# Attention with query and key parts loaded by the pair and maxima one and a half pairs ahead, and a reordered recurrent layer

## The chip, the cores and the metric

The kernel runs on one core of a Trainium2 chip. The metric is the device time of one execution, in microseconds (us). The engines are named as in the profile: PE (TensorE), DVE (VectorE), ACT (ScalarE), POOL (GpSimd) and SP (SyncE, which here only issues DMAs). Each runs its own list of instructions in order and waits on semaphores that the others and the DMAs raise.

## The reference

A small language model tower of two layers over 8 sequences of 1024 tokens with 128 channels. The parts that the change touches:

```python
h = take(weight, x)                                    # embedding
h = h + rwkv(layernorm(h))                             # recurrent layer
h = h + nibble_ffn(layernorm(h))                       # writes past channel 127 only, so it returns its input
h = h + attention(layernorm(h)) @ w_out + b_out        # up to 5 levels, 8 heads of 16 channels
h = h + moe(layernorm(h))                              # 64 experts, top 2

# rwkv: x = x + Wo(sigmoid(xr Wr) * wkv(xk Wk, xv Wv));  h = layernorm(x)
#       x + sigmoid(fr Fr) * (square(relu(fk Fk)) Fv)

def attn_level(x):
    q, k, v = x @ w_qkv + b_qkv                        # 8 heads of 16
    attn = softmax(q k^T / sqrt(128))
    entropy = mean(-sum(attn * log(attn))) / log(1024)
    return attn @ v, entropy
def fractal(x, depth):
    out, entropy = attn_level(x)
    return out + (entropy < 0.8) * fractal(out, depth + 1)   # down to depth 4
```

For the inputs given, two of the five levels are computed: the kernel reads a flag and skips the others.

## The kernel before

It has three stages that follow one another: the recurrent layer (0 to about 526 us of the profile's time), the attention (level 0 from 526 to 1668 us, level 1 from 1686 to 2811 us) and the experts (to the end).

**Recurrent layer.** A software pipeline over the 8 sequences ("blocks" of 1024 tokens). One step works on three of them, in `step(f, b, e)` of every engine: the front of block f (normalize, project k, v and r, the wkv scans, multiply by Wo), the back of block b = f-1 (second normalization, the hidden layer of 512 channels in four blocks of 128, its value product) and the end of block e = f-2 (the last normalization ahead of the attention). PE, DVE, ACT and POOL each have their own order of these parts, and semaphores tie them. On DVE the order is `front_norm`, `end_attention`, `back_norm`, `front_args`, `back_mix`, `front_wkv`, `back_gate`, `emb_stats(f+1)`, `front_out`, `back_nibble(b)`. `front_norm` (L297) waits for POOL's `rstd_emb`; `back_gate` (L371) waits for `kv_done`, the last of the value blocks on PE. ACT's order puts `normalize` of block e ahead of `hB`, for which `back_mix` (L362) waits.

**Attention.** A level has 32 slots, each a pair of heads of one sequence; p = s % 4 is the pair's number in its sequence. Queries and keys are split into three bf16 parts (`ka`, `qa`; a ring of four pairs, `PAIRS = 4`), because the products of parts (3, 2 and 1 of them, `PRODUCTS`) are summed by one matmul over 96 rows. PE projects the parts, ACT and POOL split them, SP writes them to DRAM (`store_parts`, `parts_dram`) and reads them back in the layout of rows that the matmul needs (`load_parts`). For each slot the row maxima must be known ahead: PE computes raw scores in 16 units of four matmuls (L1314, `unit`), DVE reduces each to 32 maxima (L995), `join_groups` (L1002) and `split_max` (L1014 to L1021) turn them into three bf16 rows, PE transposes those (`turn_max`, use "m", L1321), DVE copies them (L1026) and SP sends them into rows of `qa` (`send_max`, L823). A slot has 16 steps; in step i PE does `scores_T(i+1)` (L1352), one unit for the pair two slots later, and `products(i)` (L1359), while ACT does the exponentials (L1241). Other work that shares the PSUM tile `misc` with the transposed maxima is put in steps by `uses_at` and `TM_AT`: projections for later sequences (x0, x1, qa, qb, t0 to t7), the outputs (o0, p1), the maxima (m). Each use of `misc` waits until the one before it has been copied away (`misc_free`). SP's slot issues `load_parts(s+3)`, `send_max(s+1)` and `store_parts` in this order; for p = 1 the load comes last.

```python
for h in range(2):
    load_head(r, t, h, qk_in[r][h])        # SP, L794: six transfers for each head
...
if i % TPB == 0:                           # PE, slot: before units 0 and 8
    pe.wait_ge(qk_in[r][i // TPB], fill(level, s + 2) * (16 * N_QK))
unit(r, i, (g + 2) * STEPS + i)
```

Each level has a prologue: the 16 units of pair 0, the 16 units of pair 1, and then slot 0.

Of the kernel before, what the change touches and what calls it, by code (L numbers as in the profile page):

```python
# [14 lines left out]
P = 128  # L15
# [29 lines left out]
def stage_rwkv(nc, io, H_tok, X_tok, scratch, ident, slot_x, pair_y):  # L45
    with ExitStack() as ctx:
# [27 lines left out]
        exponent = sb("exponent", [P, TPB])  # L74
# [13 lines left out]
        rs = [sb(f"rs{n}", [P, TPB]) for n in range(N_LN)]  # L88
        nmean = [sb(f"nmean{n}", [P, TPB]) for n in range(N_LN)]
        nb = [sb(f"nb{n}", [P, TPB]) for n in range(N_LN)]  # L90
        rs_ln1 = sb("rs_ln1", [P, TPB])
# [78 lines left out]
        with nc.Block() as block:  # L170
# [20 lines left out]
            def _(pool):  # L191
# [9 lines left out]
                def rstd_emb(f):  # L201
                    r, v = rs[LN_EMB], rs_ln1
# [4 lines left out]
                    pool.drain()  # L207
                    pool.tensor_tensor(v[:, :], v[:, :], r[:, :], ALU.mult)
                    pool.drain()
                    pool.tensor_scalar(v[:, :], v[:, :], LN_EPS, None, ALU.add)  # L210
                    pool.drain()
                    pool.tensor_tensor(v[:, :], v[:, :], exponent[:, :], ALU.pow)
                    pool.drain()
                    pool.tensor_tensor(v[:, :], v[:, :], r[:, :], ALU.mult)
                    pool.tensor_tensor(nb[LN_EMB][:, :], nmean[LN_EMB][:, :], r[:, :], ALU.mult).then_inc(rstd_ready[LN_EMB], 1)

                def rstd(n, count):
                    pool.wait_ge(var_ready[n], count)
                    pool.tensor_tensor(rs[n][:, :], veps[n][:, :], exponent[:, :], ALU.pow)
                    pool.drain()  # L220

                def step(f, b, e, emb_next=True):
                    if e is not None:
# [15 lines left out]
                    if b is not None:  # L239
                        rstd(LN_NIB, b + 1)  # L240
                        pool.tensor_tensor(nb[LN_NIB][:, :], nmean[LN_NIB][:, :], rs[LN_NIB][:, :], ALU.mult)
                        pool.tensor_scalar(rs[LN_NIB][:, :], rs[LN_NIB][:, :], 1.0, None,
                                           ALU.add).then_inc(rstd_ready[LN_NIB], 1)
                    if f is not None:

                        pool.tensor_tensor(emb_x2, emb_kept, x2, ALU.add).then_inc(sum_ready, 1)
# [14 lines left out]
            def _(dve):  # L261
# [23 lines left out]
                def ln_stats(n, tile):  # L285
# [7 lines left out]
                    dve.tensor_scalar(veps[n][:, :], mv[n][:, :, 1], LN_EPS, None, ALU.add).then_inc(var_ready[n], 1)  # L293
# [54 lines left out]
                def front_out(f):  # L348

                    dve.wait_ge(x1_ready, f + 1)  # L350
                    dve.wait_ge(wo_done, f + 1)
# [15 lines left out]
                def back_gate(b):  # L367
# [3 lines left out]
                    dve.tensor_tensor(rk[:, :], gateB[:, :], B0[:, :], ALU.mult).then_inc(rk_ready, 1)  # L371
# [18 lines left out]
                def step(f, b, e, emb_next=True):  # L390
                    if f is not None:
                        front_norm(f)
                    if e is not None:
                        end_attention(e)
                    if b is not None:
                        back_norm(b)
                    if f is not None:
# [3 lines left out]
                    if f is not None:  # L401
                        front_wkv(f)
                    if b is not None:
                        back_gate(b)
                    if f is not None:
                        if emb_next:
                            emb_stats(f + 1)
                        front_out(f)
                    if b is not None:
                        back_nibble(b)  # L410
# [11 lines left out]
            def _(act):  # L422
# [15 lines left out]
                def step(f, b, e):  # L438
# [10 lines left out]
                    if e is not None:  # L449
                        act.wait_ge(rstd_ready[LN_ATT], e + 1)  # L450
# [1653 lines left out]
```

## Time and profile before

| | us |
|---|---|
| median of 3 runs | 3380.48 (3376.95 to 3380.74) |
| the profiled execution | 3386.61 |
| its span, first to last instruction | 3384.8 |
| mean granted TensorE clock | 0.886 of full |
| PE busy | 2671.1 (79%) |
| DVE busy | 2341.4 (69%) |
| ACT busy | 1627.6 (48%) |
| POOL busy | 1260.7 (37%) |

The profile is of one execution of this table's second line, which is 6.1 us over the median. Busy times are of the whole span; what an engine waits for is read from the waits and the timelines in the section of rows. A timeline row gives the start in us, the busy time of the group, engine, line, operation, output and inputs, the count, and in brackets the idle time before it with what ended it.

### The profile page before, as it was taken

How to read it: one execution, taken by the hardware profiler on the slowest of the kernel's cores; microseconds unless marked ns; L12 is line 12 of the kernel's file. 1: busy time of each engine (PE TensorE's matmuls, PEld its weight loads, DVE VectorE, ACT ScalarE, POOL GpSimd, SP SyncE). 2: the span in 40 equal slices, each digit the busy share in tenths (PEclk: the TensorE clock that was granted, in tenths of full speed). 3: DMA queues.
4: the chain of work that ended last, by engine and by line, in shares of the span. 5: the costliest groups of instructions: out<-in, count | busy, mean ns of one | idle time of the engine just before them, and what ended most of it. 6: DMA issues, size and time to landing. Idle time of an engine off the chain costs nothing. (4 is left out here: it accounts for less than half of the span.)

```text
span 3384.8 us, 57908 instructions
## 1 busy us (share of the span) xinstructions
PE 2671.1 (79%) x17373; PEld 1244.5 (37%) x17373; DVE 2341.4 (69%) x4505; ACT 1627.6 (48%) x2841; POOL 1260.7 (37%) x1940
## 2 busy tenths in 40 slices
PE   2767664999999999999779999999999995553461
PEld 1333321344444444444314444444444442332230
DVE  5888855777777777777367777777777762886224
ACT  2535341456565666565516565666656563331110
POOL 4344413324342433343124333333333321455562
PEclk8878785899999999999959999999999997776675
DMA  1500001011010110110010011010110100000436
GB/s 48 187 6 12 6 0 44 20 50 37 30 48 32 37 45 24 47 39 21 3 57 30 30 48 36 33 48 24 45 39 20 52 8 7 23 11 9 109 93 166
DMA packets 138047, 137.40 MB, mean 41 GB/s; under 512 B 39611, under 2 KB 104153, under 8 KB 137728
## 3 DMA queue, kind: packets, MB, share of 16 engines
q1 hardware_dynamic: 127488, 122.28, 11.2%
q0 software_dynamic: 10240, 11.25, 1.2%
q8 instruction: 154, 2.52, 0.3%
q14 instruction: 165, 1.35, 0.1%
HBM read 79.44 MB, written 63.05 MB: 42 GB/s over the span
## 5 line engine op out<-in xcount | busy, mean ns | idle before, releaser
L1241 ACT ACTIVATE s_pt<-s_scoreT 128x512 f32<-128x512 f32 x2048 | 1110.9, 596 | 760.2 <-PE s_scoreT L1352 607.6
L995 DVE TENSOR_REDUCE s_mg<-s_score 128x32 f32<-128x1024 f32 x1024 | 1242.7, 1222 | 263.7 <-PE s_score L1314 233.9
L1359 PE MATMUL s_psV<-s_pt,s_v_aug 128*64 128x512 f32 x4096 | 1070.9, 597 | 1.3 <-ACT s_oT L1225 0.9
L1314 PE MATMUL s_score<-s_ka,s_qa 96*64 96x512 bf16 x4096 | 652.6, 394 | 62.2 <-DMA s_qa<-parts_dram 38.8
L1352 PE MATMUL s_scoreT<-s_qa,s_ka 99*64 99x512 bf16 x4096 | 650.9, 384 | 49.4 <-ACT s_pt L1241 38.2
L1352 PEld LDWEIGHTS s_scoreT<-s_qa,s_ka 99*64 99x64 bf16 x4096 | 239.6, 109 | 601.5 <-ACT s_pt L1241 419.0
L896 POOL TENSOR_TENSOR s_mg<-s_mg,s_mx 128x512 f32<-128x512 f32 x64 | 67.0, 1047 | 1022.4 <-DVE s_mx L1002 1022.4
L1359 PEld LDWEIGHTS s_psV<-s_pt,s_v_aug 128*64 128x64 f32 x4096 | 301.7, 136 | 175.1 <-ACT s_oT L1225 22.3
L1314 PEld LDWEIGHTS s_score<-s_ka,s_qa 96*64 96x64 bf16 x4096 | 247.1, 111 | 278.1 <-DVE s_mg L995 74.5
L1614 POOL DMA_INDIRECT slot_x<-s_rows,s_slot_b x128 | 127.9, 999 | 118.7 <-DVE s_slot_b L1732 79.4
L1927 POOL DMA_INDIRECT pair_y<-s_ye,s_xe x128 | 125.1, 977 | 72.5 <-issue 37.3
L889 POOL TENSOR_TENSOR s_mg<-s_mg 128x256 f32<-128x256 f32 (+4 forms) x320 | 126.1, 394 | 69.7 <-issue 17.9
L861 POOL TENSOR_TENSOR s_parts<-s_qk,s_parts 128x1024 bf16<-128x1024 f32 x32 | 68.0, 2126 | 156.1 <-ACT s_parts L1221 156.1
L889 POOL TENSOR_TENSOR s_sq<-s_sq 128x256 f32<-128x256 f32 (+3 forms) x256 | 109.7, 429 | 38.1 <-issue 2.6
L1982 DVE TENSOR_TENSOR s_gT<-s_sg,s_psH 128x256 f32<-128x256 f32 x32 | 13.5, 421 | 155.3 <-ACT s_sg L1972 155.3
L1295 PE MATMUL s_misc<-s_w_tm,s_xT 128*64 128x384 f32 x512 | 113.0, 523 | 6.3 <-DVE s_qkv L1030 4.7
L994 DVE TENSOR_REDUCE s_all_low<-s_score 128x1 f32<-128x32 f32 x64 | 12.2, 191 | 150.0 <-PE s_score L1314 150.0
L1030 DVE TENSOR_TENSOR s_qkv<-s_misc,s_b_tm 128x384 f32<-128x384 f32 x128 | 71.1, 555 | 64.6 <-PE s_misc L1295 64.3
L1370 PEld LDWEIGHTS s_misc<-ident,s_oT 128*64 128x64 f32 x2048 | 86.0, 140 | 77.0 <-issue 77.0
L1941 PE MATMUL s_psX<-ident,s_xe 128*128 128x128 f32 x128 | 27.4, 353 | 100.4 <-DMA s_w<-in_w 100.4
L490 PE MATMUL s_psB<-s_fk,s_w_fk 128*128 128x512 f32 x128 | 75.7, 743 | 39.0 <-DVE s_fk L364 22.6
L485 PE MATMUL s_psF<-ident,s_den 128*128 128x128 f32 x64 | 15.7, 427 | 102.8 <-DVE s_den L297 102.8
(267 smaller groups left out, 3353.6 us busy)
## 6 DMA issues: line engine op xcount, KB each, us to landing
parts_dram<-s_parts SPq DMA_DIRECT2D x32, 768.0 KB, 3.3
s_ka<-parts_dram SPq DMA_DIRECT2D x128, 96.0 KB
s_qa<-parts_dram SPq DMA_DIRECT2D x128, 96.0 KB
slot_x<-s_empty SPq DMA_DIRECT2D x16, 516.0 KB, 7.0
s_xe<-slot_x SPq DMA_DIRECT2D x32, 258.0 KB, 2.8
pair_y<-s_empty SPq DMA_DIRECT2D x16, 512.0 KB, 7.0
s_ka<-parts_dram SPq DMA_DIRECT2D x128, 64.0 KB
s_qa<-parts_dram SPq DMA_DIRECT2D x128, 64.0 KB
```

What stands on the lines that cost most here:

```text
L490: last = pe.matmul(dst[:, bass.ts(h, HALF)], w, src[:, bass.ts(h, HALF)], start=start, stop=stop)
L889: pool.tensor_tensor(tile[:, :, 0:width], tile[:, :, 0:width], tile[:, :, width:2 * width], ALU.add)
L995: dve.tensor_reduce(mg[s % 2][:, i, :], score[:, i % 2, :, :].rearrange("p b n -> p (b n)").rearrange("p (g n) -> p g n", g=GROUPS), AX.X, ...
L1030: dve.tensor_tensor(qkv[:, j, :], misc[:, 0:3 * D], b_tm[:, :], ALU.add).then_inc(misc_free, 1)
L1241: act.activation(pt[:, h, i % 2, :], scoreT[:, h, :], ACT.Exp, scale=SCALE).then_inc(exp_done, 1)
L1295: last = pe.matmul(misc[c * TILE:(c + 1) * TILE, 0:3 * D], xT[:, bass.ts(2 * j + c, TILE)], w_tm[:, :], start=True, stop=True)
L1314: last = pe.matmul(score[c * TILE:(c + 1) * TILE, i % 2, half, :], qa[r][0:KROWS, h, bass.ts(2 * t + c, TILE)], ka[r][0:KROWS, h, bass.ts( ...
L1352: last = pe.matmul(scoreT[c * TILE:(c + 1) * TILE, h, :], ka[p][:, h, bass.ts(2 * t + c, TILE)], qa[p][:, h, bass.ts(th, HALF)], start=Tru ...
L1359: last = pe.matmul(psV[h * VW:(h + 1) * VW, :], v_aug[p][:, t, h, :], pt[:, h, i % 2, :], start=(t == 0), stop=(t == TPB - 1))
L1370: last = pe.matmul(misc[c * TILE:(c + 1) * TILE, j * 2 * OW:(j + 1) * 2 * OW], oT[:, th, bass.ts(2 * j + c, TILE)], used, start=True, stop ...
L1614: pool.indirect_dma_start(out=slot_x, out_offset=bass.IndirectOffsetOnAxis(ap=slot_b[:, k, j:j + 1], axis=0), in_=rows[k][:, j, :], in_off ...
L1927: pool.indirect_dma_start(out=pair_y, out_offset=bass.IndirectOffsetOnAxis(ap=xe[r][:, u, D:ROW].bitcast(I32), axis=0), in_=ye[r][:, u, :] ...
```

## The change

The maxima and the loads of the attention:

- A pair's parts are loaded by six DMAs for both heads instead of six for each head. `parts_dram` gets the layout [slot, part, row, token], so that a row of a transfer holds the 2048 values of both heads (4096 bytes) instead of 1024. One semaphore a pair tells that all six landed. `w_qk` is given in its final order and loaded by one DMA.
- The units run one and a half pairs ahead (`AHEAD = 8`): steps 0 to 7 of slot s do units 8 to 15 of pair s+1, steps 8 to 15 do units 0 to 7 of pair s+2. The prologue does 16 units of pair 0 and 8 of pair 1.
- `join_groups` moves from step 1 to 7, `split_max` from 3 to 8, the maxima's transposition "m" from 8 to 10, "o0" from 10 to 12, the row sums from 12 to 14, `join_keys` from 14 to 15, ACT's `raise_gaps` from 4 to 12; t1 and t2 of p = 1 from steps 13 and 14 to 11 and 13. POOL's parts of a slot change order to match.

The recurrent layer:

- POOL's `rstd_emb` is one power over 16 columns instead of a power, two products, a sum, a power and a product; DVE writes one more small operand for it.
- DVE's order becomes `front_norm`, `back_nibble(e)`, `back_norm`, `end_attention(e)`, `front_args`, `back_mix`, `front_wkv`, `emb_stats(f+1)`, `back_gate`, `front_out`; POOL does the rstd of `back_nibble` and the sum `emb_x2` first in its step.
- PE accumulates the value blocks in F1, between the hidden blocks, after a wait for `gate_ready`; before, all four came at the end, in B0.
- ACT does `hB` ahead of `normalize`, and the sigmoid of r ahead of the copy of v.

```diff
+TM_AT = {1: {9: 0, 11: 1, 13: 2, 15: 3}, 2: {9: 4, 13: 5}, 3: {4: 6, 6: 7}}
+AHEAD = STEPS // 2
+def unit_at(s, i):
+    pair, j = (s + 1, i + AHEAD) if i < AHEAD else (s + 2, i - AHEAD)
+    return (pair, j) if pair < SLOTS else None
@@ uses_at
-    if s < SLOTS - 1 and i == 8:
+    if s < SLOTS - 1 and i == 10:
         uses += ["m"]
-    if i == 10:
+    if i == 12:
         uses += ["o0"]
@@ SP
-                    for h in range(2):
-                        load_head(r, t, h, qk_in[r][h])
+                    load_pair(r, t, qk_in[r])
+                def load_pair(r, t, landed):
                     half = t % 2
+                    of = (parts_dram[t // 2][:, half * 4 * HD:(half + 1) * 4 * HD, :]
+                          .rearrange("s (g c a) n -> g s c (a n)", g=2, c=HD))
                     at = 0
                     for part, n in PRODUCTS:
                         rows = slice(at * HD, (at + n) * HD)
+                        sp.dma_start(ka[r][rows, :, :].rearrange("p h n -> p (h n)"), of[1, 0:n, :, :]).then_inc(landed, 16)
+                        sp.dma_start(qa[r][rows, :, :].rearrange("p h n -> p (h n)"),
+                                     of[0, part:part + 1, :, :].broadcast_to([n, HD, 2 * SEQ])).then_inc(landed, 16)
                         at += n
@@ DVE, slot of the attention
-                        if with_unit(s):
-                            reduce_unit(s + 2, i, level)
+                        if unit_at(s, i) is not None:
+                            reduce_unit(*unit_at(s, i), level)
...
-                        if i == 1 and with_max(s):
-                            join_groups(s + 1)
                         if i == 2 and s > 0:
                             row_sums((s - 1) % PAIRS, 1, (s - 1) // PAIRS)
-                        if i == 3 and with_max(s):
+                        if i == AHEAD - 1 and with_max(s):
+                            join_groups(s + 1)
+                        if i == AHEAD and with_max(s):
                             split_max((p + 1) % PAIRS, s + 1)
-                        if i == 12:
+                        if i == 14:
                             row_sums(p, 0, b)
@@ PE, slot of the attention
-                        if with_unit(s):
-                            if i % TPB == 0:
-                                pe.wait_ge(qk_in[r][i // TPB], fill(level, s + 2) * (16 * N_QK))
-                            unit(r, i, (g + 2) * STEPS + i)
+                        if unit_at(s, i) is not None:
+                            pair, j = unit_at(s, i)
+                            if j == 0:
+                                pe.wait_ge(qk_in[pair % PAIRS], fill(level, pair) * (16 * N_QK))
+                            unit(pair % PAIRS, j, (level * SLOTS + pair) * STEPS + j)
@@ POOL, rstd_emb
-                    pool.tensor_tensor(r[:, :], veps[LN_EMB][:, :], exponent[:, :], ALU.pow)
+                    pool.tensor_tensor(rs_emb[:, :, :].rearrange("p a t -> p (a t)"),
+                                       veps_emb[:, :, :].rearrange("p a t -> p (a t)"), exponent[:, :], ALU.pow)
                     pool.drain()
-                    pool.tensor_tensor(v[:, :], mv[LN_EMB][:, :, 1], r[:, :], ALU.mult)
...
-                    pool.tensor_tensor(v[:, :], v[:, :], exponent[:, :], ALU.pow)
...
+                    pool.tensor_tensor(nb[LN_EMB][:, :], nmean[LN_EMB][:, :], rs[LN_EMB], ALU.mult).then_inc(rstd_ready[LN_EMB], 1)
@@ ACT, recurrent layer
-                        act.wait_ge(proj, 3 * f + 2)
+                        act.wait_ge(proj, 3 * f + 3)
+                        act.activation(gate[:, :], F1[:, :], ACT.Sigmoid).then_inc(gate_ready, 1)
                         act.activation(vs[:, :], F0[:, :], ACT.Copy).then_inc(kv_copied, 1)
@@ PE, recurrent layer
-                        for j in range(HID // P):
-                            hidden_block(j, b)
+                        hidden_block(0, b)
+                        hidden_block(1, b)
+                        if f is not None:
+                            pe.wait_ge(gate_ready, f + 1)
+                        for j in range(2):
+                            hidden_block(j + 2, b)
+                            value_block(j, b)
                         pe.wait_ge(relu_out, 4 * b + 3)
                         shifted(B1, TO_FR, hB).then_inc(fr_done, 1)
+                        value_block(2, b)
                         pe.wait_ge(relu_out, 4 * b + 4)
-                        for j in range(HID // P):
-                            last = wide(B0, w_fv[:, j, :], hidden[:, j, :], start=(j == 0), stop=(j == HID // P - 1))
-                        last.then_inc(kv_done, 1)
+                        value_block(3, b).then_inc(kv_done, 1)
```

Three places in the order of the instructions. The first is DVE's loop of the recurrent layer, from the last product of the wkv (s_y) to the statistics of the residual (ACC). Before:

```order
L346 TENSOR_TENSOR s_y<-s_num,s_den 128x1024
L371 TENSOR_TENSOR s_rk<-s_gateB,s_psB 128x1024
L305 ISA
L287 BN_STATS s_stats<-s_emb 128x6 x8
L290 BN_AGGR s_mv<-s_stats 128x2 x8
L292 TENSOR_SCALAR s_nmean<-s_mv 128x8
L293 TENSOR_SCALAR s_veps<-s_mv 128x8
L352 TENSOR_TENSOR ACC<-s_x,s_psF 128x1024
```

In the changed kernel, at the same place:

```order
L344 TENSOR_TENSOR s_y<-s_num,s_den 128x1024
L303 ISA
L281 BN_STATS s_stats<-s_emb 128x6 x8
L284 BN_AGGR s_mv<-s_stats 128x2 x8
L286 TENSOR_SCALAR s_nmean<-s_mv 128x8
L289 TENSOR_SCALAR s_veps_emb<-s_mv 128x8
L290 TENSOR_SCALAR s_veps_emb<-s_mv 128x8
L371 TENSOR_TENSOR s_rk<-s_gateB,s_psF 128x1024
L352 TENSOR_TENSOR ACC<-s_x,s_psF 128x1024
```

The gate's product (L371) has moved behind the statistics of the next embedding, and it reads F1 (s_psF) instead of B0 (s_psB).

The second is PE's loop of the recurrent layer, the hidden blocks (s_w_fk), the receptance (s_hB) and the value blocks (s_w_fv). Before:

```order
L490 MATMUL s_psB<-s_fk,s_w_fk 128x512 x4
L496 ISA
L490 MATMUL s_psB<-s_fk,s_w_fk 128x512 x2
L496 REGISTER_ALU
L490 MATMUL s_psB<-s_fk,s_w_fk 128x512 x2
L521 REGISTER_ALU
L490 MATMUL s_psB<-s_hB,s_w_now 128x512 x2
L490 MATMUL s_psB<-s_hB,s_w_prev 128x512 x2
L523 REGISTER_ALU
L490 MATMUL s_psB<-ACC,s_w_fv 128x512 x8
L530 MATMUL s_psF<-s_w_o,s_y 128x128 x8
```

In the changed kernel:

```order
L485 MATMUL s_psB<-s_fk,s_w_fk 128x512 x4
L491 ISA
L485 MATMUL s_psB<-s_fk,s_w_fk 128x512 x2
L485 MATMUL s_psF<-ACC,s_w_fv 128x512 x2
L491 REGISTER_ALU
L485 MATMUL s_psB<-s_fk,s_w_fk 128x512 x2
L485 MATMUL s_psF<-ACC,s_w_fv 128x512 x2
L524 REGISTER_ALU
L485 MATMUL s_psB<-s_hB,s_w_now 128x512 x2
L485 MATMUL s_psB<-s_hB,s_w_prev 128x512 x2
L485 MATMUL s_psF<-ACC,s_w_fv 128x512 x2
L527 REGISTER_ALU
```

Two of the four value blocks now stand between the hidden blocks and one directly behind the receptance, so that one (2 matmuls) is left behind the last wait.

The third is DVE in a slot of the attention of kind p = 1, around the copy of the transposed maxima (s_mT) and of the first projection for a later sequence (s_qkv, the use "t0" in step 9); the TENSOR_REDUCE to s_mg is a unit's reduction. Before:

```order
L995 TENSOR_REDUCE s_mg<-s_score 128x32
L1025 REGISTER_ALU
L1026 CAST s_mT<-s_misc 48x128
L990 REGISTER_ALU
L995 TENSOR_REDUCE s_mg<-s_score 128x32
L1081 REGISTER_ALU
L1029 REGISTER_ALU
L1030 TENSOR_TENSOR s_qkv<-s_misc,s_b_tm 128x384
```

In the changed kernel:

```order
L1027 TENSOR_TENSOR s_mparts<-s_mrest,s_mparts 128x16
L996 REGISTER_ALU
L1001 TENSOR_REDUCE s_mg<-s_score 128x32
L1087 REGISTER_ALU
L1035 REGISTER_ALU
L1036 TENSOR_TENSOR s_qkv<-s_misc,s_b_tm 128x384
L996 REGISTER_ALU
L1001 TENSOR_REDUCE s_mg<-s_score 128x32
L1031 REGISTER_ALU
L1032 CAST s_mT<-s_misc 48x128
```

The maxima's copy has moved behind the copy of the projection, and the splitting (its last operation is the first row) has moved from step 3 to directly ahead of it.

## Rows read from the trace of the kernel before

**Rows 1.** Windows: us, busy us of each engine, clock, DMA share, GB/s
```profile
0.00:560.00 560.00, 322.51 (x865) 153.42 (x865) 411.72 (x959) 215.32 (x288) 213.50 (x205) 0.80 0.13 40
...
660.00:2900.00 2240.00, 2055.94 (x14973) 924.30 (x14970) 1599.63 (x2680) 1283.70 (x2367) 751.88 (x1405) 0.96 0.10 34
```

**Rows 2.** Waits, attention slots: who waits for whom, us, times, longest
```profile
PE s_score L1314 <- DMA s_qa<-parts_dram: 33.2, 15, 5.6
...
PE s_score L1314 <- DVE s_mg L995: 17.6, 32, 1.2
```

**Rows 3.** PE timeline, slot 14: start, us, engine, line, [idle <-releaser]
```profile
1094.73 0.62 PE L1314 MATMUL s_score<-s_ka,s_qa 96*64 96x512 bf16 x4 [3.24 <-DMA s_qa<-parts_dram]
```

**Rows 4.** ACT timeline, start of slot 14
```profile
1091.39 1.11 ACT L1241 ACTIVATE s_pt<-s_scoreT 128x512 f32<-128x512 f32 x2
1098.05 1.09 ACT L1241 ACTIVATE s_pt<-s_scoreT 128x512 f32<-128x512 f32 x2 [5.55 <-PE s_scoreT L1352]
```

**Rows 5.** ACT timeline, slot 16: steps 0 to 1 and 6 to 7
```profile
1161.13 1.11 ACT L1241 ACTIVATE s_pt<-s_scoreT 128x512 f32<-128x512 f32 x2
1163.25 1.08 ACT L1241 ACTIVATE s_pt<-s_scoreT 128x512 f32<-128x512 f32 x2 [1.01 <-PE s_scoreT L1352]
...
1171.88 1.09 ACT L1241 ACTIVATE s_pt<-s_scoreT 128x512 f32<-128x512 f32 x2 [0.64 <-PE s_scoreT L1352]
1174.41 1.08 ACT L1241 ACTIVATE s_pt<-s_scoreT 128x512 f32<-128x512 f32 x2 [1.44 <-PE s_scoreT L1352]
```

**Rows 6.** DVE timeline, slot 16: joining and splitting of the maxima
```profile
1165.21 0.69 DVE L1002 TENSOR_REDUCE s_mx<-s_mg 128x16 f32<-128x512 f32 x1
...
1169.72 0.17 DVE L1014 TENSOR_SCALAR s_mparts<-s_mx 128x16 bf16<-128x16 f32 x1
...
1171.38 3.49 DVE L995 TENSOR_REDUCE s_mg<-s_score 128x32 f32<-128x1024 f32 x3 [0.16 <-issue]
```

**Rows 7.** DVE timeline, prologue of level 0: 16 reductions of pair 1
```profile
599.28 19.05 DVE L995 TENSOR_REDUCE s_mg<-s_score 128x32 f32<-128x1024 f32 x16
```

**Rows 8.** SP's queue: first load of pair 0
```profile
563.92 0.89 SPq L804 DMA_DIRECT2D s_ka<-parts_dram  x1
```

**Rows 9.** PE timeline: first unit of pair 0
```profile
572.24 1.06 PE L1314 MATMUL s_score<-s_ka,s_qa 96*64 96x512 bf16 x4 [5.56 <-DMA s_qa<-parts_dram]
```

**Rows 10.** Window during the loads of the prologue
```profile
566.00:580.00 14.00, 7.95 (x38) 2.53 (x36) 6.24 (x8) 1.32 (x2) 6.36 (x3) 0.62 0.24 78
```

**Rows 11.** SP's queue, slot 16: maxima sent to the query tile
```profile
1178.22 1.82 SPq L823 DMA_DIRECT2D s_qa<-s_mT  x3
```

**Rows 12.** PE timeline, slot 16: first scores of pair 17
```profile
1188.32 0.64 PE L1352 MATMUL s_scoreT<-s_qa,s_ka 99*64 99x512 bf16 x4
```

**Rows 13.** DMA issues, count, KB, median us to landing
```profile
s_qa<-s_mT SPq DMA_DIRECT2D x192, 4.0 KB, 1.8
```

**Rows 14.** Waits, recurrent layer (0 to 525 us)
```profile
DVE s_rk L371 <- PE s_psB L490: 50.4, 8, 21.8
...
DVE s_den L297 <- POOL s_nb L215: 7.3, 2, 6.0
...
DVE H_tok L386 <- POOL s_rs L242: 6.1, 8, 2.3
...
DVE s_rk L362 <- ACT s_hB L454: 4.5, 1, 4.5
```

**Rows 15.** POOL timeline: first and last operation of rstd_emb of block 1
```profile
67.85 1.67 POOL L204 TENSOR_TENSOR s_rs<-s_veps,s_exponent 128x8 f32<-128x8 f32 x1 [23.79 <-DVE s_veps L293]
...
73.78 0.20 POOL L215 TENSOR_TENSOR s_nb<-s_nmean,s_rs 128x8 f32<-128x8 f32 x1
```

**Rows 16.** DVE timeline: front_norm of blocks 2 and 7
```profile
130.76 2.16 DVE L297 TENSOR_SCALAR s_den<-s_emb,s_mv,s_rs_ln 128x128 f32<-128x128 f32 x8
...
413.59 2.17 DVE L297 TENSOR_SCALAR s_den<-s_emb,s_mv,s_rs_ln 128x128 f32<-128x128 f32 x8
```

**Rows 17.** DVE timeline: back_gate of the last block
```profile
506.94 1.22 DVE L371 TENSOR_TENSOR s_rk<-s_gateB,s_psB 128x1024 f32<-128x1024 f32 x1 [21.77 <-PE s_psB L490]
```

More of the change, by code:

```diff
@@ L350, in front_out @@
                     dve.wait_ge(x1_ready, f + 1)
+                    if not (isinstance(f, int) and f == 0):
+                        dve.wait_ge(sum_ready, f)
                     dve.wait_ge(wo_done, f + 1)
@@ L497, in hidden_block, with value_block @@
                     wide((B1, B0)[j % 2], w_fk[:, bass.ts(j, P)], fk).then_inc(relu_in, 1)
+                def value_block(j, b):
+                    return wide(F1, w_fv[:, j, :], hidden[:, j, :], start=(j == 0), stop=(j == HID // P - 1))
                 def shifted(dst, k, h):
@@ L690, in stage_attention @@
         parts_out = sem("parts_out")
-        qk_in = [[sem(f"qk_in{r}_{h}") for h in range(2)] for r in range(PAIRS)]
+        qk_in = [sem(f"qk_in{r}") for r in range(PAIRS)]
         m_in = [sem(f"m_in{r}") for r in range(PAIRS)]
@@ L925, in slot @@
                     start = projected_at(s)
-                    if with_max(s):
-                        gaps(s + 1, level)
                     if p == 0:
@@ L932, in slot @@
                         values(3)
+                    if s > 0:
+                        add_output((s - 1) % PAIRS, (s - 1) // PAIRS, use(level, s, "p1") + 1)
+                    if p == 0 and not last:
+                        pool.drain()
+                        stage(level, b + 1)
                     if p == 3 and not last:
-                        room_of(s + 1, level)
                         wait_apart(pool, misc_free, use(level, s, "t7") + 1 + BEGIN, preset)
@@ L937, in slot @@
                         values(1)
-                        squares(s + 1, level)
                     elif with_max(s):
                         squares(s + 1, level)
-                        room_of(s + 1, level)
-                    if p == 0 and not last:
-                        pool.drain()
-                        stage(level, b + 1)
+                    if with_max(s):
+                        gaps(s + 1, level)
+                    if p == 3 and not last:
+                        squares(s + 1, level)
                     if start is not None:
                         split(level * PROJECTIONS + (start // 2 + 1))
-                    if s > 0:
-                        add_output((s - 1) % PAIRS, (s - 1) // PAIRS, use(level, s, "p1") + 1)
+                    if with_max(s):
+                        room_of(s + 1, level)
                     if s == SLOTS - 1:
@@ L1162, in body @@
                     copy_max(first_use(level, "m0") + 1)
-                    for i in range(STEPS):
+                    for i in range(AHEAD):
                         reduce_unit(1, i, level)
@@ L1376, in first_scores @@
                     p = s % PAIRS
-                    for h in range(2):
-                        pe.wait_ge(qk_in[p][h], fill(level, s) * (16 * N_QK))
+                    pe.wait_ge(qk_in[p], fill(level, s) * (16 * N_QK))
                     pe.wait_ge(m_in[p], fill(level, s) * (16 * N_M))
```

110 lines of the change are left out of this document (45 added, 65 removed).

## The prediction, made before the changed kernel had run

> **What bounds the kernel now.** I read the busy time by windows first [rows 1]. Between 660 and 2900 us PE is busy 2055.9 of 2240 us at a clock of 0.96: the attention is PE's, and what can be won there is PE's waits and matmuls. In the first 560 us DVE is busy 411.7 us and PE 322.5 at a clock of 0.80: the recurrent layer is a chain that passes mostly through DVE, so DVE's waits are what counts. Next came the waits by who is waited for: on PE in the attention slots, the units wait for the loads of the parts (33.2 us in 15 waits) and for DVE's reductions (17.6 us in 32) [rows 2]; on DVE in the recurrent layer, the gate's product L371 waits 50.4 us in 8 for PE's value blocks, and three smaller ones follow [rows 14]. Last I read timelines of PE, ACT and DVE in single slots and steps. A slot's length is read from ACT's exponentials, which come once a step. The experts, from 2900 us, are not touched.
>
> **The loads' wait in p = 2 slots.** In slot 14 PE's unit of step 1 waits 3.24 us for a load [rows 3]. It is the first unit of pair s+2, whose parts were issued only behind the store, late in the slot before. On ACT the exponentials of steps 0 and 1 stand 1098.05 - 1091.39 = 6.66 us apart [rows 4], against 1163.25 - 1161.13 = 2.12 in a slot without that wait [rows 5]; the excess is more than the wait on PE's row. The waits of PE alone are 33.2 less one of 5.6 in the second prologue, 27.6 us. Taken from the exponentials' spacing in steps 1 and 2, the excess over the 14 slots of this kind runs from 7.1 us in slot 2 of level 0 to 1.9 in slot 26 of level 1, and sums to 41.3. After the change the first unit of that pair comes in step 8, eight steps of 1.73 us or some 14 us later, while six DMAs instead of twelve are issued. The merged load may land up to 5 us later than a first head alone (below), which leaves cover of about 8 us. **-41.3**; bounds -27.6 and -41.3, and I take the upper one, because ACT's spacing is what the slot costs.
>
> **The backlog of DVE in p = 0.** In slot 16 the exponentials of steps 6 and 7 are 1174.41 - 1171.88 = 2.53 us apart and the idle time ahead is 1.44 instead of 0.64 [rows 5]: PE waits for a score buffer, since on DVE the joining (0.69 us and a 0.16), row sums and the splitting (1169.72 to 1171.38, 1.66 us with its gaps) fall in steps 1 to 3 and three reductions run back to back behind them [rows 6]. A unit and its reduction (19.05 / 16 = 1.19 us [rows 7]) leave about 0.5 us of a 1.73 us step to spare, so such a backlog lasts some steps. Summed over the slots, this stall is 8.25 us a level, 16.5 in all; the wait row says 17.6 [rows 2]. Afterwards row sums stay in step 2 and the rest goes to steps 7 and 8: **-16.5** (bounds 0, if the same backlog only moves, and -17.6).
>
> **Prologues and ends.** Eight units fewer ahead of slot 0: 8 x 1.19 = -9.5 a level [rows 7], because PE there follows DVE's reductions. Against it, PE's first unit needs both heads. The first load is issued at 563.92 [rows 8] and the first unit starts at 572.24 [rows 9]: 8.3 us for 384 KB. The loads move 78 GB/s [rows 10], so the second 384 KB cost 5.0 us more. The eight units return in slot 30, whose steps without units take 1.29 to 1.37 us: some +2.4. Together -2.1 a level, **-4.3** (bounds -14 if the wider rows load twice as fast, +6 if they don't land until much later).
>
> The row first: with twelve DMAs in flight the window shows a DMA share of 0.24 and 78 GB/s [rows 10]. The Trainium skill (DMA: Bandwidth & Descriptors, "Why a DMA increments its semaphore by 16 and not by 1") says that a DMA is spread over the largest number of engines up to 16 that divides the slowest dimension of both sides. Here that dimension is the number of products, 3 or 2, before and after, so a merged load is spread no wider and carries twice the bytes on each engine; this speaks against the change. By that rule the pair lands 5 us later than the head did; were it spread over twice the engines, the +5.0 would be 0 and the total 10 us lower. The share of about a quarter agrees with few engines at work.
>
> **A new wait at the maxima.** "m" moves to step 10, behind t0 (p = 1) and t4 (p = 2) in step 9, which use the same PSUM tile. DVE comes to step 9 late: joining 0.85 and splitting 1.66 in steps 7 and 8 against 2 x 0.5 of slack leave it about 1.5 us behind; half a us is made good in step 9, and the copy of the projection follows its reduction. PE's `turn_max` then waits about 0.7 us, and everything behind it on PE, scores, unit and products, waits too, and ACT for them. The present order has a stall of 0.27 there. +0.43 x 28 slots of these kinds = **+12** (bounds 0 and +20: 0.7 in all 28 without a credit). The "o0" in step 12 has 3 us more behind it; I cost it at nothing, hidden by the tile's free time.
>
> POOL's new order puts gaps ahead of split, which makes the store about 1.4 us later; it is covered by the 8 us above. `w_qk` by one transfer is hidden by the recurrent layer's end.
>
> **The recurrent layer.** Five steady steps run from 130.76 to 413.59 [rows 16], 56.6 us each. L371's 50.4 us [rows 14] are 21.8 in the last block [rows 17], 3.4 and 3.0 in the first and seventh, and 22.2 in the five steady ones, 4.4 each. Afterwards the value blocks end earlier on PE and the statistics of the next embedding (2.6 us) fill DVE ahead of L371, so this wait goes. The waits at L297 and L386, 0.3 and 0.2, go as well, and the extra small operand costs 0.16: -4.7 a step, -23.6. The first step with a back gives -3.0. `rstd_emb` now takes 6.1 us (67.85 to 73.98 [rows 15]) and would take one power, a gap and a product, 1.67 + 0.8 + 0.2 = 2.7: DVE waits for it 7.3 us in two places [rows 14], of which I take -4.0. In the tail three waits, 3.04 at L371, 2.30 at L386 and 4.48 at L362 (`hB` behind `normalize` on ACT) [rows 14], go but for 0.5: -9.3. The 21.8 us of PE and ACT in the last block [rows 17] shorten by the value blocks that now run beside the squares: -1.5, a small share, since the hidden blocks still wait for ACT. Sum **-41.4** (bounds -18 and -48: only what the statistics fill, or all of it and the 1 us of L315's waits a step too).
>
> **Sum.** -41.3 - 16.5 - 4.3 + 12 - 41.4 = -91.5 on the profiled 3386.6, 3295.1. The median is 6.1 us under the profiled execution: **3289 us**.
>
> **The rivals.**
> (A) As summed: 3289, chance 0.57, its own range 3272 to 3306.
> (B) The recurrent layer gives half. `value_block` shares F1 with the projection of r and waits for the sigmoid, and PE is at 0.80 of its clock there [rows 1]; if `kv_done` comes no earlier, only the 2.6 us of statistics are filled in each step: 5 x 2.1 and half of the tail less. 3289 + 10.5 + 9 = 3309. For it speaks that hidden blocks wait for ACT either way; against it, that three of four value blocks leave the end. Chance 0.17.
> (C) The wait at the maxima is larger and comes in all kinds of slot, because the backlog of 1.5 us meets `turn_max` undiminished: 0.7 to 1.1 us x 62 slots = 43 to 68 instead of 12: 3320 to 3345. Against it, in p = 0 and p = 3 nothing holds the tile in steps 8 and 9. Chance 0.12.
> (D) Slower than before: the maxima come late. In slot 16 they are sent from 1178.22 to 1180.04 [rows 11], land 1.8 us after issue [rows 13], and are needed at 1188.32 [rows 12]: 6.5 us of cover. Two steps of 1.73 and the lateness of 0.7 take 4.2, which leaves 2.3. Each us beyond costs 62 us. It decides when the maxima come 2.3 + 91.5 / 62 = 3.8 us later than I expect, by the row sums or by queueing on SP. SP has the pair's loads ahead of `send_max` in three kinds of slot, but they are issued at its start. Chance 0.04.
> (E) More than the sum: the merged load lands sooner, half as many issues, and no stall at the maxima: -12 - 10 = 3267. Chance 0.10.
>
> **How the numbers follow.** 80% is to lie between 3258 (E with its spread) and 3328 (A, B and the lower half of C): 0.57 + 0.17 + 0.09 and 0.04 of C, some 0.85. What a measurement can tell here is about 0.2%, 7 us. A, B, E and nearly all of C are faster: 0.94. No change needs C and a lost load term together, 0.02; slower is D, 0.04.
>
> **What would show it.** PE's wait on `parts_dram` leaves the slots and grows in the prologues to about 10 us; p = 2 slots come to about 33.9 us; p = 0 slots to about 29.9. The row of PE at `turn_max` shows a wait for a copy of s_qkv. The steady steps of the recurrent layer take about 52 us, and L371's wait is left only in the last block. The prediction is wrong if the loads take the place of other waits in step 8, if the steps 9 to 12 of each slot grow by more than a us, or if first scores wait for the maxima's DMA.

## The result, and the profile after it

The changed kernel takes 3433.4 us (median of 4 runs, 3429.8 to 3440.2) against 3380.6 before: 1.016 times as long, 95% interval 1.0141 to 1.0178. The forecast was 3289 and faster; it is 53 us slower.

The windows answer to [rows 1] (us, busy us and count of PE, weight loads, DVE, ACT and POOL, granted clock, DMA share, GB/s):

```profile
0.00:560.00 560.00, 336.78 (x933) 159.47 (x933) 428.55 (x983) 218.97 (x292) 220.07 (x174) 0.80 0.14 46
...
660.00:2900.00 2240.00, 2027.34 (x14657) 865.89 (x14654) 1651.91 (x2547) 1249.35 (x2314) 737.50 (x1383) 0.95 0.10 33
```

In the same 2240 us of the attention PE is busy for 2027.3 us instead of 2055.9: it waits more. Who it waits for is in the waits of 617 to 2900 us, which answer to [rows 2]; L1320 is the unit (L1314 before), L1327 is `turn_max` (L1321 before).

```profile
PE s_misc L1327 <- DVE s_qkv L1036: 82.4, 28, 3.0
...
PE s_score L1320 <- DMA s_qa<-parts_dram: 12.1, 1, 12.1
...
PE s_score L1320 <- DVE s_mg L1001: 9.8, 23, 1.0
```

The loads' wait has left the slots (the 12.1 is the second prologue) and the wait for a score buffer has fallen from 17.6 to 9.8. In their place stands one that was forecast at 0.7 us a time: 28 waits of `turn_max` for the copy of t0 or t4, 82.4 us, up to 3.0 each. DVE's timeline of slot 5 (kind p = 1), from the joining of the maxima to the copy of the transposed ones, shows what is late; it answers to [rows 6]:

```profile
774.40 0.69 DVE L1008 TENSOR_REDUCE s_mx<-s_mg 128x16 f32<-128x512 f32 x1
...
776.80 2.00 DVE L1020 TENSOR_SCALAR s_mparts<-s_mx 128x16 bf16<-128x16 f32 x1
778.87 0.17 DVE L1022 SCALAR_TENSOR_TENSOR s_mrest<-s_mx,s_mparts 128x16 f32<-128x16 f32 x1
779.12 1.95 DVE L1025 CAST s_mparts<-s_mrest 128x16 bf16<-128x16 f32 x1
781.15 0.18 DVE L1027 TENSOR_TENSOR s_mparts<-s_mrest,s_mparts 128x16 bf16<-128x16 f32 x1
781.49 1.23 DVE L1001 TENSOR_REDUCE s_mg<-s_score 128x32 f32<-128x1024 f32 x1 [0.17 <-issue]
782.63 0.55 DVE L1036 TENSOR_TENSOR s_qkv<-s_misc,s_b_tm 128x384 f32<-128x384 f32 x1
783.10 1.22 DVE L1001 TENSOR_REDUCE s_mg<-s_score 128x32 f32<-128x1024 f32 x1
784.23 0.27 DVE L1032 CAST s_mT<-s_misc 48x128 bf16<-48x128 f32 x1
```

`split_max` is L1020 to L1027: four operations on 16 columns. They take 776.80 to 781.33, 4.5 us, and 4.69 to the start of the next reduction, where [rows 6] has 1.66. Two of them are slow, the TENSOR_SCALAR with 2.00 us (0.17 in [rows 6]) and the CAST with 1.95. POOL's timeline of the same stretch:

```profile
776.63 2.13 POOL L866 TENSOR_TENSOR s_parts<-s_qk,s_parts 128x1024 bf16<-128x1024 f32 x1
778.91 2.13 POOL L868 TENSOR_TENSOR s_qk<-s_qk,s_parts 128x1024 f32<-128x1024 f32 x1
781.18 2.13 POOL L870 TENSOR_TENSOR s_parts<-s_qk,s_parts 128x1024 bf16<-128x1024 f32 x1
```

L1020 ends at 778.80 and POOL's first operation of `split` at 778.76; L1025 ends at 781.07 and the second at 781.04. Each of the two slow operations ends with the operation of POOL beside which it began, and the two quick ones fall in POOL's gaps or just ahead of its next one. On PE:

```profile
779.33 1.02 PE L1365 MATMUL s_psV<-s_pt,s_v_aug 128*64 128x512 f32 x4
783.33 0.22 PE L1327 MATMUL s_misc<-ident_bf,s_mparts 128*48 128x128 bf16 x1 [2.97 <-DVE s_qkv L1036]
783.44 0.62 PE L1358 MATMUL s_scoreT<-s_qa,s_ka 99*64 99x512 bf16 x4
```

PE stands for 2.97 us, scores, unit and products queued behind `turn_max`, and ACT behind them. The same wait has two prices. The windows below (columns as in [rows 1]) are of slot 6 and slot 10 (both p = 2), each the stretch of PE's wait and the one behind it:

```profile
816.00:820.60 4.60, 1.72 (x12) 0.50 (x8) 4.21 (x7) 1.09 (x2) 4.32 (x3) 0.90 0.00 0
820.60:826.50 5.90, 5.81 (x23) 2.47 (x25) 2.82 (x4) 2.69 (x5) 2.39 (x8) 0.50 0.24 85
956.30:960.80 4.50, 1.68 (x12) 0.50 (x8) 4.11 (x7) 1.09 (x2) 4.22 (x3) 1.00 0.00 0
960.80:966.70 5.90, 5.76 (x53) 3.00 (x55) 5.13 (x9) 3.77 (x7) 2.58 (x8) 1.00 0.29 106
```

Behind a wait of 2.96 us the granted clock is 0.50 (the level of 1.2 GHz) for 5.9 us in slot 6, and 1.00 (2.4 GHz) in slot 10, so slot 6 takes 39.5 us and slot 10 takes 36.7, by the spacing of ACT's first exponentials. In 17 of the 28 slots with the wait the lengths are of the first sort: 38.2 to 39.8 us in ten of p = 2, and 40.5 instead of 38.8 in seven of p = 1. Without the wait, in e1, the slots take 33.5 us (p = 2) and 35.6 (p = 1).

The difference of the spans (3384.8 before, 3432.9 after) by part, over both levels, from the spacing of ACT's exponentials:

| part | forecast | measured |
|---|---|---|
| loads' wait in p = 2, steps 1 and 2 | -41.3 | -41.3 |
| score buffer, step 7 | -16.5 | -16.5 |
| steps 8 to 15, maxima and outputs moved | +12 | +142.2 |
| slot 30 | +4.8 | +5.6 |
| first prologue | -4.5 | -2.3 |
| second prologue and level ends | -4.6 | -5.4 |
| recurrent layer | -41.4 | -34.3 |
| sum | -91.5 | +48.0 |

The recurrent layer is read at the attention's first matmul (543.5 us before, 509.3 after). The row of the second prologue and level ends is what is left over: 3.6 us less between the levels, 2.8 less in the experts, which the change doesn't touch, and 1.0 more in other steps.

The score buffer's row needs a second look. PE's waits for it in step 7 (12.8 us in 18 waits before) are gone, but of the 9.8 us left 6.2 are new: 14 waits in step 12 of p = 3 slots, which had none there. So a part of DVE's backlog only moved, and its price stands in the row "steps 8 to 15".

In the first prologue 8 units fewer shorten the time from the first unit to the first exponential by 9.3 us (45.3 to 36.0), and from the first load to the first unit it takes 15.5 us instead of 8.3 [rows 8, 9]:

```profile
529.48 0.90 SPq L809 DMA_DIRECT2D s_ka<-parts_dram  x1
...
535.10 0.78 SPq L809 DMA_DIRECT2D s_ka<-parts_dram  x1
535.92 3.02 SPq L810 DMA_DIRECT2D s_qa<-parts_dram  x1
538.99 2.27 SPq L809 DMA_DIRECT2D s_ka<-parts_dram  x1
```

```profile
544.98 1.06 PE L1320 MATMUL s_score<-s_ka,s_qa 96*64 96x512 bf16 x4 [12.74 <-DMA s_qa<-parts_dram]
```

The first fence is SP's queue (start and duration of an issue): the first load is issued at 529.48 and the first unit starts at 544.98. The tenth and eleventh issues take 3.02 and 2.27 us, where others take 0.4 to 0.9. They belong to the second pair's six loads, so they are no part of the 15.5 us; that they are held up by the transfers already under way is likely, but no run shows it.

### The profile page after: what moved, and what is told of

Read it like the earlier page. It is cut to its first block and busy times, and to the rows that moved or that the text cites. A ratio compares the mean times of both kernels' runs of the same rounds, so it can differ in the third digit from the quotient of the medians.

```text
span 3432.9 us, 57409 instructions
## 1 busy us (share of the span) xinstructions
PE 2689.7 (78%) x17373; PEld 1217.0 (35%) x17373; DVE 2443.9 (71%) x4513; ACT 1629.0 (47%) x2841; POOL 1259.8 (37%) x1900
## 5 line engine op out<-in xcount | busy, mean ns | idle before, releaser
L1320 PE MATMUL s_score<-s_ka,s_qa 96*64 96x512 bf16 x4096 | 646.7, 394 | 39.1 <-DMA s_qa<-parts_dram 24.9
L1358 PEld LDWEIGHTS s_scoreT<-s_qa,s_ka 99*64 99x64 bf16 x4096 | 230.7, 110 | 610.9 <-ACT s_pt L1247 481.0
L1365 PEld LDWEIGHTS s_psV<-s_pt,s_v_aug 128*64 128x64 f32 x4096 | 293.0, 138 | 191.8 <-ACT s_oT L1231 21.8
L1320 PEld LDWEIGHTS s_score<-s_ka,s_qa 96*64 96x64 bf16 x4096 | 238.9, 112 | 255.3 <-DVE s_mg L1001 50.8
L877 POOL TENSOR_TENSOR ACC<-ACC,X_tok 128x256 f32<-128x256 f32 x64 | 46.5, 727 | 491.9 <-DVE X_tok L1050 491.9
L894 POOL TENSOR_TENSOR s_mg<-s_mg 128x256 f32<-128x256 f32 (+4 forms) x320 | 125.9, 393 | 209.0 <-ACT s_mg L1237 172.0
L885 POOL COPY s_v_aug<-s_qkv 128x256 f32<-128x256 f32 x64 | 25.6, 400 | 297.3 <-DVE s_qkv L1036 175.3
L212 POOL TENSOR_TENSOR s_rs<-s_veps,s_exponent 128x8 f32<-128x8 f32 x24 | 52.5, 2186 | 130.4 <-DVE s_veps L290 130.4
```

The costliest lines, as they stand in the source:

```text
L894: pool.tensor_tensor(tile[:, :, 0:width], tile[:, :, 0:width], tile[:, :, width:2 * width], ALU.add)
L1320: last = pe.matmul(score[c * TILE:(c + 1) * TILE, i % 2, half, :], qa[r][0:KROWS, h, bass.ts(2 * t + c, TILE)], ka[r][0:KROWS, h, bass.ts( ...
L1358: last = pe.matmul(scoreT[c * TILE:(c + 1) * TILE, h, :], ka[p][:, h, bass.ts(2 * t + c, TILE)], qa[p][:, h, bass.ts(th, HALF)], start=Tru ...
L1365: last = pe.matmul(psV[h * VW:(h + 1) * VW, :], v_aug[p][:, t, h, :], pt[:, h, i % 2, :], start=(t == 0), stop=(t == TPB - 1))
```

## The experiments

Theory P: DVE's splitting waits for POOL's operations on the parts beside it. Its rival O: the time is lost because splitting, the copy of t0 or t4 and `turn_max` stand right behind one another, however quick they are. The prediction's own +12 is a mild form of O.

**e1.** POOL starts `split` when DVE is through with the maxima:

```diff
                     if start is not None:
+                        pool.wait_ge(m_ready, level * SLOTS + s + 2)
                         split(level * PROJECTIONS + (start // 2 + 1))
```

> The changed kernel with one wait more: in slots of kind p = 1 and 2 POOL starts its three operations on the parts (2.13 us each) only when DVE has split the maxima (m_ready). Theory P: DVE's TENSOR_SCALAR and CAST in the splitting, 2.00 and 1.95 us on 16 columns, wait for POOL's operations beside them; so they fall to 0.2 to 0.5 us, PE's wait of 3.0 us at turn_max falls under 1 us in 28 slots a level pair, and most of the 131 us that steps 11 to 13 of p = 1 and 2 gained go: about 3320 us. Theory O: the time is lost because the splitting and the copy of t0 or t4 stand right ahead of turn_max, however quick they are: within 10 us of 3433.

Measured: 3303.6 us, 0.9771 times the kernel before (0.9754 to 0.9787). DVE's timeline of slot 5 in e1, the same four operations, and below it POOL's:

```profile
764.95 0.17 DVE L1021 TENSOR_SCALAR s_mparts<-s_mx 128x16 bf16<-128x16 f32 x1
765.20 0.17 DVE L1023 SCALAR_TENSOR_TENSOR s_mrest<-s_mx,s_mparts 128x16 f32<-128x16 f32 x1
765.45 0.17 DVE L1026 CAST s_mparts<-s_mrest 128x16 bf16<-128x16 f32 x1
765.70 0.18 DVE L1028 TENSOR_TENSOR s_mparts<-s_mrest,s_mparts 128x16 bf16<-128x16 f32 x1
766.04 1.23 DVE L1002 TENSOR_REDUCE s_mg<-s_score 128x32 f32<-128x1024 f32 x1 [0.17 <-issue]
767.19 0.55 DVE L1037 TENSOR_TENSOR s_qkv<-s_misc,s_b_tm 128x384 f32<-128x384 f32 x1
```

```profile
766.11 2.13 POOL L866 TENSOR_TENSOR s_parts<-s_qk,s_parts 128x1024 bf16<-128x1024 f32 x1 [1.38 <-DVE s_mparts L1028]
768.38 2.14 POOL L868 TENSOR_TENSOR s_qk<-s_qk,s_parts 128x1024 f32<-128x1024 f32 x1
```

The TENSOR_SCALAR and the CAST take 0.17 us each, the four 0.93 with their gaps, and PE has no wait at `turn_max` left in the slots. The line "steps 8 to 15" of the table comes to +13.9. One wait more on POOL, which starts its work 1.4 us later, gives 130 us back. O would have left the kernel where it was, and falls.

**e2.** The splitting as seven TENSOR_REDUCE over one or two elements, at the same place, beside the same operations of POOL:

```diff
-                    dve.tensor_scalar(mparts[:, 0, :], mx[:, r, :], -1.0, None, ALU.mult)
...
-                    dve.tensor_copy(mparts[:, 1, :], mrest[:, :])
...
+                    red(duo[:, 0, :], one(mx[:, r, :]))
+                    red(mparts[:, 0, :], one(mx[:, r, :]), negate=True)
+                    red(duo[:, 1, :], one(mparts[:, 0, :]))
+                    red(trio[:, 0, :], two(duo[:, :, :]), ALU.add, negate=True)
+                    red(mparts[:, 1, :], one(trio[:, 0, :]))
+                    red(trio[:, 1, :], one(mparts[:, 1, :]), negate=True)
+                    red(mparts[:, 2, :], two(trio[:, :, :]), ALU.add).then_inc(m_ready, 1)
```

> The changed kernel with the splitting of the maxima written as seven TENSOR_REDUCE over one or two elements, in place of TENSOR_SCALAR, SCALAR_TENSOR_TENSOR, CAST and TENSOR_TENSOR; nothing moved. Theory P, with the waiting tied to the form of the instruction: seven operations of about 0.25 us instead of 4.5 us in all, PE's wait at turn_max 0.5 to 1.2 us, about 3335 us. Theory P with any form waiting for POOL: no less than 3430. Theory O: seven operations for four, 3433 to 3445.

Measured: 3327.7 us, 0.9845 (0.9828 to 0.9861). The first and the last of the seven in slot 5, and POOL's operation beside them:

```profile
767.00 0.17 DVE L1022 TENSOR_REDUCE s_top_each<-s_mx 128x16 f32<-128x16 f32 x1
767.24 0.17 DVE L1022 TENSOR_REDUCE s_mparts<-s_mx 128x16 bf16<-128x16 f32 x1
...
768.48 0.19 DVE L1022 TENSOR_REDUCE s_mparts<-s_top_each 128x16 bf16<-128x32 f32 x1
```

```profile
766.84 2.13 POOL L866 TENSOR_TENSOR s_parts<-s_qk,s_parts 128x1024 bf16<-128x1024 f32 x1
```

All seven run to the end inside POOL's 766.84 to 768.97, 0.17 to 0.19 us each. So POOL's being busy does not stop every operation of DVE: the form of DVE's instruction decides as well. The Trainium skill (SBUF — State Buffer, "Who interferes with whom") says that copy, cast and tensor_scalar can enter a mode in which DVE takes the port pair that it shares with GpSimd, that whoever comes first holds it for the whole instruction, and that tensor_reduce never does. The traces agree: 2.00 and 1.95 us for TENSOR_SCALAR and CAST beside POOL, 0.17 for each without POOL, 0.17 for a reduction beside it. e2 is 24 us slower than e1; 17 of them lie in the slots, where about half a us a slot is left in step 11 of p = 1 and 2 and in step 12 of p = 0.

**e3.** t0 and t4 out of the way of `turn_max`:

```diff
-TM_AT = {1: {9: 0, 11: 1, 13: 2, 15: 3}, 2: {9: 4, 13: 5}, 3: {4: 6, 6: 7}}
+TM_AT = {1: {11: 0, 13: 1, 14: 2, 15: 3}, 2: {11: 4, 13: 5}, 3: {4: 6, 6: 7}}
```

> The changed kernel with the projections t0 and t4 in step 11 instead of 9 (t1 and t2 in 13 and 14), so that turn_max in step 10 has nothing ahead of it in the PSUM tile and waits only for the splitting. Theory O: the stall goes, about 3320 us. Theory P: turn_max waits for the late splitting instead of the late copy, some 2 us in place of 3, and t0's copy comes after it: 3380 to 3410.

Measured: 3412.5 us, 1.0084 (1.0063 to 1.0105); P's expectation was 3380 to 3410, O's 3320. The wait moved as P has it, to the splitting itself, and is 1.84 us; steps 11 and 12 then still take 3.9 and 4.5 us against 1.8 and 1.7 in slots of p = 0. The waits of `turn_max` (L1327) in the trace of e3:

```profile
PE s_misc L1327 <- DVE s_mparts L1027: 60.1, 30, 4.6
```

Of these 60.1 us, 9.2 are two waits in the prologues. The granted clock behind the wait is 0.70 in one slot, 779.4 to 785.0 us, a mean of both levels. In four of the 28 slots it stays at 1.00, and they are 1.6 us shorter than the others of their kind (38.4 against 40.0 at p = 1). What else is in those two steps was not taken apart.

**e4.** The kernel before with the load part of the change's diff (`load_pair`, one semaphore, `w_qk`) and nothing else.

> The kernel before with the loads by the pair alone (six DMAs of twice the size, one semaphore, w_qk by one transfer); maxima still two pairs ahead, recurrent layer as before. In the profile of the changed kernel the first pair takes 15.5 us from its first issue to the first unit, against 8.3 for the first head before. Theory: each first unit waits 5 to 7 us more, in 14 slots of p = 2 and two prologues: 80 to 115 us slower than before, 3460 to 3495. Rival, half as many issues on SP make the pair land as early as the head did: 3370 to 3395.

Measured: 3509.3 us, 1.0382 (1.0365 to 1.0399), 127 us slower than before, beyond the expected 115. The waits of the units for the loads (L1312 here) in 617 to 2900 us, to be held against [rows 2]:

```profile
PE s_score L1312 <- DMA s_qa<-parts_dram: 125.9, 15, 11.6
```

125.9 us instead of 33.2, in the same 15 waits. That is 6.2 us more a wait on PE's row; by ACT's spacing the 14 slots of p = 2 are 7.6 us longer each. By itself the merged load is a loss each time that something waits for it; the half pair of distance is what hides it. e4 changes two things at once, the wider rows and the one semaphore that makes the first unit wait for both heads, and no run separates them.

**e5.** The kernel before with the change to the recurrent layer alone.

> The kernel before with the change to the recurrent layer alone. In the profile of the changed kernel the attention stage starts 34.3 us earlier than before, where the prediction had 41.4. If the two parts are independent: 34 us less than before, about 3347. Rival: part of the 34 us comes from the attention's own start (w_qk by one transfer), then the gain here is under 30.

Measured: 3340.5 us, 0.9873 (0.985 to 0.9896), 43 less in the medians (the interval allows 35 to 51). In its profile slot 0 starts 33.6 us earlier than before, about what the changed kernel's start of the attention shows (34.3), so the gain is the recurrent layer's and not the attention's start. Of the other 12.8 us between the two profiled spans (3384.8 and 3338.4), 6.5 are in the slots, 5.4 of them at the loads' wait of p = 2, and 5.6 in the experts. The edit touches neither. The experts take 568.8 to 575.0 us over the traces of all runs, from the last slot's last exponentials to the end.

**e6.** e1 with the loads by the head, and with them the old layout of `parts_dram`, a semaphore for each head and `w_qk` by two DMAs. The main lines:

```diff
-                    load_pair(r, t, qk_in[r])
+                    for h in range(2):
+                        load_head(r, t, h, qk_in[r][h])
```

> e1_split_after with the parts loaded by the head again, twelve DMAs a pair, all else as in e1. Theory: the merged load costs only where nothing covers it, in the prologues: 15.5 us from first issue to first unit against 8.3, in one or two levels, so 7 to 14 us less than e1, and the slots have no wait for either load. Rival: with twelve issues on SP the parts come too late for step 8 of p = 2 or the maxima's sends queue behind them: the slots lengthen and e1 stays faster.

Measured: 3291.2 us, 0.973 (0.9711 to 0.9749), 12.4 less than e1. The slots of the two agree within 1.0 us in all; the gain lies in the prologues, 5.4 us in the first (9.4 instead of 14.7 from the first load to the first unit) and 6.6 between the levels. So merging the loads brought nothing that the distance of one and a half pairs doesn't, and cost about 12 us.

**e7.** e1 with ACT's wait at a slot's turn as in the other steps:

```diff
-                        act.wait_ge(pv_done, g * STEPS + max(i - 1, 0) + BEGIN)
+                        act.wait_ge(pv_done, g * STEPS + (i - 1 if i + s > 0 else 0) + BEGIN)
```

> e1_split_after with one wait loosened: ACT's first exponentials of a slot wait for 15 products of the slot before instead of 16, as they do in every other step. At each slot's end the exponentials of steps 15 and 0 stand 3.33 us apart against 1.73. Theory: ACT waits there for a product that its buffer doesn't need; 1.0 to 1.6 us x 62 slots = 60 to 100 us less than e1, about 3225. Rival: PE is busy then and its queue (copying out of the accumulator, turning the output) is what the slot waits for: under 15 us.

Measured: 3240.5 us, 0.958 (0.9562 to 0.9598), 63 less than e1. The gap of 3.33 us between the exponentials of steps 15 and 0 is 1.73, and 0.4 to 1.0 us a slot comes back in steps 0 and 1.

**e8.** e7 with ACT's `normalize` behind the squares in the recurrent layer:

```diff
-                    if e is not None:
-                        act.wait_ge(rstd_ready[LN_ATT], e + 1)
-                        normalize(LN_ATT, lambda j: X_tok[:, e * TPB + j, :], lambda j: H_tok[:, e * TPB + j, :])
                     if f is not None:
                         for k, buf in enumerate((e1b, e2b, ratio)):
...
                             squared_relu(j, b)
+                    if e is not None:
+                        act.wait_ge(rstd_ready[LN_ATT], e + 1)
+                        normalize(LN_ATT, lambda j: X_tok[:, e * TPB + j, :], lambda j: H_tok[:, e * TPB + j, :])
```

> e7_slot_turn with ACT's normalize of block e moved from ahead of the exponentials to behind the squares in the recurrent layer. In the changed kernel DVE waits 1.60 us for the second exponential in a steady step, since ACT does normalize first and that waits for an end_attention that now comes later. Theory: the wait of 1.6 us goes in five steps, 6 to 9 us less than e7. Rival: normalize delays the sigmoid of the gate and L371 waits in its place: no less than e7.

Measured: 3231.7 us, 0.9552 (0.9534 to 0.9571), 8.8 less than e7. The wait of L328 is gone from its trace, and the first load is issued 8.6 us earlier.

**e9.** e8 with the loads by the head.

> e8_normalize_late with the parts loaded by the head, as in e6. If the gains are independent (e6 against e1 was 12.4 us less): 3231.7 - 12.4 = 3219 us, 4.8% under the kernel before. Rival: with shorter slots, twelve issues a pair no longer fit ahead of the maxima's sends or of step 8 in p = 2: 3232 or more.

Measured: 3217.3 us, 0.951 (0.9492 to 0.9528): 165 us less than before, the fastest of all.

## Why the prediction was wrong

**The step that failed** is "A new wait at the maxima", +12 with bounds 0 and +20, measured +142.2. It named the place, the engine and who waits rightly (28 waits for a copy of s_qkv), but it took DVE to be late by a backlog of about 1.5 us, with `split_max` as long as in step 3 [rows 6]. In step 8 it meets POOL's `split`, and four short operations took 4.5 us. With POOL held back (e1) the same line is +13.9. So 128 of the 142 us are the collision. The slots' lengths divide them: at the full clock a slot with the wait is 3.2 us longer than in e1 (38.8 against 35.6, 36.7 against 33.5), some 90 us in 28 slots, and the 17 slots with a stretch at half clock are longer again by 1.5 to 3.1 us each, 40 us.

That e1's +13.9 is near the +12 is luck. The +12 was to be a wait at `turn_max` in slots of p = 1 and 2, and there is none in e1; these two kinds have 2.5 us of the +13.9, and 10.8 are in p = 3, where the prediction put nothing. There steps 12 and 13 grow: PE waits for DVE's reductions in step 12, and the outputs' use "o0", costed at nothing, has moved to it.

The prediction asked of POOL's new order only when the store would be late (1.4 us, "covered"), not what POOL would be doing while DVE splits. The trace of before had the pattern, even in the stretch of [rows 6]. Between its last two rows DVE had these two, and below them is what POOL did beside them:

```profile
1169.97 0.43 DVE L1016 SCALAR_TENSOR_TENSOR s_mrest<-s_mx,s_mparts 128x16 f32<-128x16 f32 x1
1170.47 0.50 DVE L1019 CAST s_mparts<-s_mrest 128x16 bf16<-128x16 f32 x1
```

```profile
1169.72 0.65 POOL L914 TENSOR_TENSOR s_sq<-s_q_tm 128x256 f32<-128x256 f32 x1 [0.17 <-issue]
1170.33 0.61 POOL L915 TENSOR_TENSOR s_sq<-s_v_aug 128x256 f32<-128x256 f32 x1
```

Both take more than twice the 0.17 us that they take alone in e1, and each ends 0.03 us behind the operation of POOL beside it (1170.40 and 1170.37, 1170.97 and 1170.94). So the 1.66 us already held two small collisions; in step 8 POOL's operations are 2.13 us long instead of 0.6. In the recurrent layer the eight operations of L386, also TENSOR_SCALAR, take 3.96 us at 246.20, beside POOL's addition L246 (2.35 us from 245.94), and 2.14 us in the last block at 515.68, where POOL has no operation.

**The other steps.** The loads' wait came as forecast (-41.3), and its upper bound from ACT's spacing was the right one. The score buffer's stall left step 7 (-16.5), but a part of the backlog came back in step 12 of p = 3, as the bound of 0 ("if the same backlog only moves") had allowed in part. Of the prologues, the 8 units gave 9.3 us of the forecast 9.5, and the merged load cost 7.2 instead of 5.0, which was sized by 78 GB/s [rows 10]; in the first prologue of the other traces with merged loads it cost 5.6 to 7.8, and why it is more than 5.0 stays open. By the Trainium skill (DMA: Bandwidth & Descriptors, "Why a DMA increments its semaphore by 16 and not by 1") a merged load is spread no wider; the times of e4 and e6 agree, and no trace shows how many engines a transfer had. The prediction's "3 or 2" leaves out the two transfers of a pair that carry one product.

The recurrent layer gave 34.3 of 41.4. The steady steps fell from 56.6 to 53.4 us instead of to 51.9. L371's wait went as forecast and one that the sum had not came up: DVE's scan L328 waits for the second exponential, 9.6 us in 6 waits, since ACT did `normalize` first. Moving that gave 8.8 us (e8). The waits of DVE in the recurrent layer answer to [rows 14]:

```profile
DVE s_rk L371 <- PE s_psF L485: 22.2, 2, 20.3
...
DVE s_bb L328 <- ACT s_e2b L459: 9.6, 6, 1.6
```

**The rivals.** C had the right place, a larger wait at the maxima, but in all kinds of slot instead of two, and at 0.7 to 1.1 us it ended at 3345; D, the only one that was slower, had the maxima arriving late, and PE's first scores never wait for them. B and E were not it. None priced the collision: the one case that reached this far was D, with the wrong cause.

With e1 as the kernel that the prediction described, the forecast is 14.6 us too low. Of these, 9.0 are in the profiled spans (-82.5 instead of -91.5): 6.5 from the recurrent layer, 2.2 from the two merged loads in the prologues (6.4 and 5.8 us where 5.0 was put), 1.9 from steps 8 to 15 and 0.7 from slot 30; the experts are 3.6 shorter, and the rest is not assigned. The other 5.6 come from the last step of the sum. It took off 6.1 us because the profiled execution of before lay that much over its median, and that of e1 lies 0.5 over its own. A part of the 6.1 may have been in the loads' wait itself, which in e5's trace is 5.4 us shorter with the same loads; it was then taken off twice. That is not shown.

## What to carry to other kernels

When an operation is moved, don't take its duration from where it stood: look at what the other engines do at the new place. For a TENSOR_SCALAR, a cast or a SCALAR_TENSOR_TENSOR on DVE, look at POOL's row of the same microseconds; in this case a short one that began beside an operation of POOL lasted until that ended. And where the old place shows the same four operations at 0.17 and at 0.50 us, ask why before adding them up. Where a small operation on one engine gates PE, its lateness can be paid twice, as the wait and as the slower clock behind it; holding POOL back by 1.4 us was the cheaper side.

## What the runs showed of the hardware

- DVE's TENSOR_SCALAR and CAST on 16 columns of 128 partitions took 2.00 and 1.95 us beside POOL's TENSOR_TENSOR of 2.13 us and ended within 0.04 us of it; 0.17 us alone. TENSOR_REDUCE on the same operands took 0.17 beside it.
- DVE's SCALAR_TENSOR_TENSOR and CAST on 16 columns took 0.43 and 0.50 us beside POOL's TENSOR_TENSOR of 0.65 and 0.61 us (before, slot 16) and ended 0.03 us after it; 0.17 alone.
- After a wait of PE of 2.96 us the granted clock was 0.50 in one slot and 1.00 in another with the same work ahead of it.
- Loads of rows of 4096 bytes were no faster than of 2048: twice the bytes took 15.5 us from the first issue to the first use (13.9 to 16.2 over the traces), against 8.3 (8.3 to 9.4), and single issues on SP took up to 3.02 us.
- A power on POOL took 2.94 us for 16 columns (POOL at 218.94 us), against 1.67 for 8 columns [rows 15].
